# An embedding-interaction tower rebuilt on units of 128 samples, with plain fp32 matmuls

**Trace summary.** One profiled execution on the slowest core, in us unless ns is written; L12 is line 12 of the kernel. 1 busy time (PEld: TensorE's weight loads), 2 busy tenths in 40 slices (PEclk: granted clock), 3 DMA queues, 4 the chain that ended last, 5 costly groups with the idle time before them and its releaser, 6 DMA issues.

```text
span 660.5 us, 18873 instructions
## 1 busy us (share of the span) xinstructions
PE 570.0 (86%) x7419; PEld 465.0 (70%) x7419; DVE 469.7 (71%) x777; ACT 375.9 (57%) x1024; POOL 447.1 (68%) x453
## 2 busy tenths in 40 slices
PE   0378777878999989999999799999999899998886
PEld 0346555666778767887888687877788688886765
DVE  3766747877796847797778777796778677887430
ACT  1134737555666737676656666674666665776232
POOL 5777787877777877787877777777777776700000
PEclk9999968988999979999999999999999999999988
DMA  7541112131213131132213221313122221201100
GB/s 234 183 154 28 25 38 38 21 71 38 55 26 70 25 64 33 35 62 48 47 26 68 43 54 28 67 29 66 27 40 56 47 49 26 53 23 29 30 1 1
DMA packets 30753, 33.96 MB, mean 51 GB/s; under 512 B 10056, under 2 KB 23120, under 8 KB 30288
## 3 DMA queue, kind: packets, MB, share of 16 engines
q1 hardware_dynamic: 17344, 19.08, 12.0%
q0 software_dynamic: 13312, 13.66, 10.6%
q10 hardware_dynamic: 16, 0.01, 0.0%
HBM read 25.37 MB, written 0.01 MB: 38 GB/s over the span
## 4 chain that ended last, share of the span: by engine, by line
DMA 59%; issue 20%; POOL 10%; PE 7%; ACT 2%; DVE 1%; SPq 1%; POOLq 0%; DVEq 0%; ACTq 0%
DMA emb<-in_tables,idx 58%; POOL emb L262 9%; POOL idx L247 1%; PE bank_u L370 1%; PE bank_h L405 1%; PE bank_m L444 1%; PE bank_h L407 1%; PE bank_h L406 1%; PE bank_m L446 1%; PE bank_m L445 1%; SPq L302 0%; PE bank_m L432 0%; PE bank_z L394 0%; DVE ssum L899 0%; DMA zs<-zc 0%
## 5 line engine op out<-in xcount | busy, mean ns | idle before, releaser
L262 POOL DMA_INDIRECT emb<-in_tables,idx x416 | 437.3, 1051 | 128.1 <-DMA emb<-in_tables,idx 116.0
L370 PE MATMUL bank_u<-mix_w,emb 128*64 128x192 f32 (+4 forms) x1024 | 122.4, 306 | 0.4 <-ACT emb L702 0.4
L370 PEld LDWEIGHTS bank_u<-mix_w,emb 128*64 128x64 f32 x1024 | 97.1, 140 | 21.8 <-issue 11.3
L911 DVE TENSOR_TENSOR u_l<-bank_u,u_h 128x512 fp32r<-128x512 f32 x64 | 44.2, 690 | 91.7 <-ACT u_h L593 91.7
L702 ACT ACTIVATE emb<-emb,rstd 128x64 f32<-128x64 f32 x416 | 106.4, 339 | 0.0
L579 ACT COPY embt<-bank_t 128x512 f32<-128x512 f32 x64 | 34.0, 532 | 106.6 <-PE bank_t L347 106.6
L916 DVE TENSOR_TENSOR tt<-bank_y,biasc 128x512 f32<-128x512 f32 x128 | 81.0, 672 | 5.2 <-PE bank_y L383 5.1
L593 ACT CAST u_h<-bank_u 128x512 fp32r<-128x512 f32 x64 | 37.4, 585 | 83.0 <-PE bank_u L370 83.0
L899 DVE TENSOR_REDUCE ssum<-sq 128x32 f32<-128x1024 f32 x64 | 77.6, 1213 | 8.0 <-ACT sq L598 7.5
L906 DVE TENSOR_TENSOR tt<-tt,srs 128x1024 f32<-128x1024 f32 x64 | 78.5, 1226 | 2.2
L357 PE MATMUL bank_g<-gram_w,embt 128*128 128x128 f32 (+1 forms) x448 | 69.2, 298 | 8.6 <-ACT embt L579 5.0
(11 more groups left out here) (133 smaller groups left out, 967.7 us busy)
## 6 DMA issues: line engine op xcount, KB each, us to landing
emb<-in_tables,idx POOLq DMA_INDIRECT x416, 2.5
zs<-zc SPq DMA_DIRECT2D x64, 70.0 KB
zs<-zc SPq DMA_DIRECT2D x64, 42.0 KB
wfull<-in_wfull SPq DMA_DIRECT2D x1, 2048.0 KB, 9.8
dtx<-in_dense_pos SPq DMA_DIRECT2D x8, 256.0 KB, 3.6
dt_f<-in_dense SPq DMA_DIRECT2D x8, 256.0 KB
wz_f<-in_wrows SPq DMA_DIRECT2D x1, 1792.0 KB, 13.8
wfull<-in_w SPq DMA_DIRECT2D x1, 1280.0 KB, 5.7
```

The costliest lines, as they stand in the source:

```text
L262: pool.indirect_dma_start(emb[:, k, D * t:D * t + D], None, x_in["tables"], bass.IndirectOffsetOnAxis(ap=idx[:, k, t:t + 1], axis=0), engi ...
L370: mm = pe.matmul(bank_u[D * a:D * a + D, o:o + PR * cnt], emb[:, k, D * t:D * t + D], mix_w[:, t, :, :].rearrange("p s v -> p (s v)")[:, w ...
```

**Old kernel.**

| what | value |
|---|---|
| measured, median of 3 | 658.45 us |
| the profiled execution, its own time | 662.31 us |
| its span | 660.5 us |
| PE busy / weight loads | 570.0 us (86%) / 465.0 us (70%) |
| DVE busy | 469.7 us (71%) |
| ACT busy | 375.9 us (57%) |
| POOL busy | 447.1 us (68%) |
| 16 DMA engines, the gathers' queue | 10.6% |
| mean granted TensorE clock | 0.971 |

**Computes.**

```python
e = stack([tbl_f[ids[:, f]] for f in range(26)], axis=1)            # [2048, 26, 64]
x = layer_norm(dense @ Wd.T, gd, bd)                                # [B, 128]
y = layer_norm(einsum('bnd,ed->bne', e, Ws), gs, bs)                # [B, 26, 128]
y = layer_norm(einsum('bne,pn->bep', y, Wsi), gsi, bsi)             # [B, 128, 32]
T = concatenate([x[:, None, :], swapaxes(y, 1, 2)], axis=1)         # [B, 33, 128]
Zflat = einsum('bnd,bmd->bnm', T, T)[:, TRIL_I, TRIL_J]             # [B, 528]
z = layer_norm(Zflat @ Wl.T, gl, bl) * (arange(512) < 384)
h = concatenate([z, dense], axis=1)
h = maximum(h @ W_top1 + b_top1, 0)                                 # 512
h = maximum(h @ W_top2 + b_top2, 0)                                 # 256
return h @ W_top3                                                   # [B, 1]
```

**Modification.** The pipeline now goes over units of 128 samples, in 64 chunks of 32 samples, unrolled. Two blocks lie side by side in `emb`, so that one tile holds 128 columns: turn, gram and mix work on both at once. `project` multiplies two halves of 64 partitions, one for each block. `products` takes four samples together: 128 weights by 136 columns, of which the diagonal blocks are copied out, from two PSUM banks in three parts. Gram results go to the bank of the turned rows. All matmuls are plain fp32; the high and low parts are gone. The scaling of the gathered rows goes from ScalarE to VectorE. The index copies of GpSimd and its wait for the rows of three blocks earlier are gone; the wait for the report of the gather before stays.

```diff
+GROUPS = ((0, 4), (4, 8), (8, 12), (12, 13))
+PARTS = ((0, 8), (8, 13))
+QUADS = ((0, 3), (3, 6), (6, 8))
+A_AT, MIX_AT, PROJ_AT, PROD_AT = 0, 4, 5, 6
+MOVE_AT, FLAT_AT, NORM_AT, TURNZ_AT = 10, 11, 13, 13
+TOP1A_AT, TOP1B_AT, TOP2_AT, TOP3_AT = 18, 21, 22, 25
+def chunk(s, lag):
+    c = s - lag
+    return (c // 4, c % 4) if 0 <= c < 4 * NU else None
...
-            for n in range(NBLK):
-                gather(n)
+            for u in range(NU):
+                e = u % EB
+                for c, (t0, t1) in enumerate(GROUPS):
+                    after(pool, mixed, 4 * (u - EB) + min(c + 2, 4))
+                    for t in range(t0, t1):
+                        for a in range(2):
+                            col = 2 * TILES * u + 2 * t + a
+                            after(pool, made, col)
+                            pool.indirect_dma_start(
+                                emb[:, e, t, D * a:D * a + D], None, x_in["tables"],
+                                bass.IndirectOffsetOnAxis(ap=ids[:, col:col + 1], axis=0), engine_sem=made,
+                            ).then_inc(emb_in[e][c], 16)
...
+            def mix(u, h):
+                e = u % EB
+                pieces = mix_pieces(h)
...
+                for c, (t, lo, cnt) in enumerate(pieces):
+                    o = PR * (lo - GRP * h)
+                    w0 = PR * (lo - first_sample(t))
+                    mm = pe.matmul(
+                        bank_u[:, o:o + PR * cnt], emb[:, e, t, :],
+                        mix_w[:, t, :, :].rearrange("p s v -> p (s v)")[:, w0:w0 + PR * cnt],
+                        start=(c == 0), stop=(c == len(pieces) - 1), skip_group_check=True)
+                mm.then_inc(mixed, 1)
...
-                pe.matmul(y, r(proj_h[:, a, :]), r(u_h[:, q, :]), start=True, stop=False)
-                pe.matmul(y, r(proj_l[:, a, :]), r(u_h[:, q, :]), start=False, stop=False)
-                pe.matmul(y, r(proj_h[:, a, :]), r(u_l[:, q, :]), start=False, stop=True
-                          ).then_inc(projected, 1)
+            def project(u, h):
+                pe.wait_ge(u_ok, 4 * u + h + 1)
+                after(pe, y_ok, 2 * (4 * u + h))
                 for a in range(2):
+                    q = slice(D * a, D * a + D)
+                    mm = pe.matmul(bank_y[a][:, :], proj[q, :], us[q, h % 2, :], start=True, stop=True)
+                mm.then_inc(projected, 1)
...
-                for g in range(8):
-                    for j in range(4):
-                        b = 32 * q + 4 * g + j
-                        mm = pe.matmul(bank_z[PR * j:PR * j + PR, ZC * g:ZC * g + ZC],
-                                       tt[:, k, b, ZC - PR:ZC], tt[:, k, b, :], start=True, stop=True)
+                at = 12 * u + 3 * h + i
+                after(pe, zc_ok, at - 1)
+                q0, q1 = QUADS[i]
+                for q in range(q0, q1):
+                    o = 4 * ZC * (q - q0)
+                    quad = tt[:, u % 2, 8 * h + q, :, :].rearrange("p c j -> p (c j)")
+                    mm = pe.matmul(bank_z[at % 2][:, o:o + 4 * ZC], quad[:, 4 * C0:4 * ZC], quad,
+                                   start=True, stop=True)
...
                 for s in slots:
-                    zh, zl = z_h[:, a, s, :], z_l[:, a, s, :]
-                    pe.matmul(bank_h[:, :], r(zh), r(wz_h[:, s, :]), start=(s == 0), stop=False)
-                    pe.matmul(bank_h[:, :], r(zh), r(wz_l[:, s, :]), start=False, stop=False)
-                    mm = pe.matmul(bank_h[:, :], r(zl), r(wz_h[:, s, :]), start=False,
-                                   stop=(s == SLOTS - 1))
+                    mm = pe.matmul(bank_h[:, :], zr[:, s, :], wz[:, s, :],
+                                   start=(s == 0), stop=(s == SLOTS - 1))
...
+                for c in (2 * pair, 2 * pair + 1):
+                    for t in (3, 4, 0, 1, 2):
+                        rhs = zt[:, t, :] if t < 3 else dense[:, j % DB, t - 3, :]
+                        mm = pe.matmul(bank_m[:, SUP * (c % 2):SUP * (c % 2) + SUP],
+                                       w1[:, t, P * c:P * c + P], rhs, start=(t == 3), stop=(t == 2))
...
+                act.copy(zbig[:, u % 2, :, C0:CZ, g0:g0 + q1 - q0],
+                         bank_z[at % 2][:, 0:4 * ZC * (q1 - q0)].rearrange("p (g c j) -> p j c g", j=4, c=ZC)
+                         ).then_inc(zc_ok, 1)
...
-            def mixed_lo(n, q):
-                dve.wait_ge(uh_ok, 2 * n + q + 1)
-                TT(r(u_l[:, q, :]), bank_u[:, :], u_h[:, q, :], ALU.subtract).then_inc(ul_ok, 1)
...
+            def scale_e(u, p):
+                t0, t1 = PARTS[p]
+                c = slice(2 * t0, 2 * t1)
+                dve.wait_ge(std_ok, 2 * u + p + 1)
+                dve.reciprocal(rstd[:, c], std[:, c]).then_inc(rstd_ok, 1)
+                dve.wait_ge(rstd_ok, 2 * u + p + 1)
+                rows = emb[:, u % EB, t0:t1, :].rearrange("p t (a d) -> p (t a) d", a=2)
+                TT(rows, rows, rstd[:, c].unsqueeze(2).broadcast_to([P, 2 * (t1 - t0), D]), ALU.mult
+                   ).then_inc(scaled, 1)
...
+            for s in range(STEPS):
+                late(s)
+                now, mi, pj, pd = chunk(s, A_AT), chunk(s, MIX_AT), chunk(s, PROJ_AT), chunk(s, PROD_AT)
+                if pj:
+                    project(*pj)
+                if pd:
+                    products(*pd, 0)
+                if mi:
+                    mix(*mi)
+                if pd:
+                    products(*pd, 1)
+                if now:
+                    turn(*now)
...
+                if now:
+                    gram(*now)
+                if pd:
+                    products(*pd, 2)
```

More of the change, by code:

```diff
@@ L26 @@
 F32 = mybir.dt.float32
-F32R = mybir.dt.float32r
 I32 = mybir.dt.int32
@@ L43 @@
 EPS = 1e-5
+UNIT = 128
+NU = B // UNIT
 BLK = 64
 TILES = BLK * NS // P
-FIRST = 8
-NBLK = B // BLK
+COLS = 2 * D
 SUP = 256
@@ L53 @@
 C0 = 2
+CZ = C0 + ZC
 LOW = PR // 2
@@ L77, in mix_pieces, with unit, sup, dense_x_of @@
     return out
+A_AT, MIX_AT, PROJ_AT, PROD_AT = 0, 4, 5, 6
+MOVE_AT, FLAT_AT, NORM_AT, TURNZ_AT = 10, 11, 13, 13
+TOP1A_AT, TOP1B_AT, TOP2_AT, TOP3_AT = 18, 21, 22, 25
+STEPS = 8 * (NSUP - 1) + TOP3_AT + 1
+def chunk(s, lag):
+    c = s - lag
+    return (c // 4, c % 4) if 0 <= c < 4 * NU else None
+def unit(s, lag):
+    c = s - lag
+    return c // 4 if c >= 0 and c % 4 == 0 and c // 4 < NU else None
+def sup(s, lag):
+    c = s - lag
+    return c // 8 if c >= 0 and c % 8 == 0 and c // 8 < NSUP else None
+def dense_x_of(s):
+    return 0 if s == 0 else sup(s, 7) + 1 if sup(s, 7) is not None and sup(s, 7) + 1 < NSUP else None
+def turn_x_of(s):
+    return 0 if s == 1 else sup(s, 0) if sup(s, 0) else None
+def sum_x_of(s):
+    return 0 if s == 2 else sup(s, 1) if sup(s, 1) else None
 def dlrm(nc, x_in, out):
@@ L216, in dlrm @@
         stored = sem("stored")
         N_SMALL = 9
+        N_LATE = 7
         def after(eng, s, value):
-            if not isinstance(value, int) or value > 0:
+            if value > 0:
                 eng.wait_ge(s, value)
[L225 to L232, removed]
@@ L244, in _ @@
         def _(pool):
[L245 to L265, removed]
@@ L327, in _ @@
+            for s in range(STEPS):
+                u = unit(s, MOVE_AT)
+                if u is not None:
+                    move_products(u)
+                i = sup(s, TOP2_AT)
+                if i is not None and i + DB < NSUP:
+                    load_dense(i + DB)
             sp.wait_ge(stored, 16 * NSUP)
@@ new lines, in gram @@
+            def gram(u, k):
+                t0, t1 = GROUPS[k]
+                pe.wait_ge(embt_ok, 4 * u + k + 1)
+                for t in range(t0, t1):
+                    o = P * (t - t0)
+                    mm = pe.matmul(bank_t[:, o:o + P], embt[:, k % 2, o:o + P], gram_w[:, :],
+                                   start=True, stop=True)
+                mm.then_inc(grammed, 1)
+            def mix(u, h):
+                e = u % EB
+                pieces = mix_pieces(h)
+                last = 0 if pieces[-1][0] < PARTS[0][1] else 1
+                if u == 0 and h == 0:
+                    pe.wait_ge(pre_v, 9)
+                pe.wait_ge(scaled, 2 * u + last + 1)
+                after(pe, u_ok, 4 * u + h)
+                for c, (t, lo, cnt) in enumerate(pieces):
[6 more added lines that the diff above has]
+                mm.then_inc(mixed, 1)
@@ new lines, in _ @@
+            for s in range(STEPS):
+                late(s)
[10 more added lines that the diff above has]
+                    turn(*now)
+                u = unit(s, FLAT_AT)
+                if u is not None:
+                    flat(u, range(0, 4))
+                u = unit(s, FLAT_AT + 1)
+                if u is not None:
+                    flat(u, range(4, SLOTS))
+                j = sup(s, TOP1A_AT)
+                if j is not None:
+                    top1(j, 0)
+                j = sup(s, TOP1B_AT)
+                if j is not None:
```

(174 more changed lines are left out.)

920 lines of the change are left out of this document (269 added, 651 removed).

**Predicted.** The prediction took TensorE, at 37 to 39 us per 128 samples against the gathers' 35.3, as the only bound: about 108 us for three units, 505 for thirteen, 85 of drain, together 698; predicted 700 us, range 665 to 735.

**After the run.** Change in run time: +7.0%.

The changed kernel takes 704.49 us, median of 10 runs (702.02 to 706.43), beside 658.37 us for the kernel before: a ratio of 1.0704, 95% interval 1.0677 to 1.0731. It is 46 us slower. The profiled execution took 710.0 us, with a span of 708.2 us and a granted clock of 0.964. It is the longest of the twelve executions on record, 5.5 us above the median, so a difference of a few us between this trace and another can be the execution's and not the kernel's.

What follows compares the result with a forecast made beforehand.

Steps and rivals of the forecast that it cites:

- TensorE becomes the only bound: In the loop, TensorE at 37 to 39 us per 128 samples exceeds the gathers' 35.3 us and alone sets the pace.
- VectorE lies off the path: Work taken off VectorE (the low parts), like ScalarE's row scaling, was claimed not to affect the time; no size given.
- its drain: After the loop, some six chunks, one move, flat and the top layers in turn: about 85 us, as long as now.
- What the kernel before is bound by: Gathers and TensorE bound it side by side: 35.3 us of gathers, about 33 us of TensorE per 128 samples.
- TensorE's new load: TensorE per 128 samples in the changed loop, after all added and saved matmul time: 37 to 39 us.
- wide products: Products on TensorE per 32 samples: 64 small instructions taking 0.73 us become 16 full ones taking 2.2 us.
- the mix: Mix on TensorE per 32 samples: 16 instructions taking 1.83 us become 8 with full weights taking 1.1 us.
- a 512-column fp32 matmul: On TensorE, plain fp32 over 512 columns takes 0.85 to 0.95 us, where a set of three passes takes 0.75 us.
- The projection: On TensorE, six passes become plain fp32; with flat and both top layers this adds 2 to 4 us per 128 samples.
- the way to the other side: 64-row projections overlap, wide products run near 0.07 us each, gathers alone bound the loop: about 640 us; faster given 0.08.
- 505 us for the last thirteen of the sixteen units: Loop after the first three units: thirteen units of 37.5 us, less top layers missing at first, with a few waits.

**Why the prediction was right, and where it was not.**

The forecast was 700 us, 665 to 735; the kernel takes 704.5 us. The direction and the size were right. Two of its steps failed, that TensorE becomes the only bound with the gathers as they are, and that VectorE lies off the path; and its drain was too short. That the sum still came within 7 us of the measured time is in part luck.

**What the kernel before is bound by.** The forecast had the gathers at 35.3 us per 128 samples and TensorE at 33 us just behind. The gathers' ends are 36.1 us apart. With 56 needless waits put among the gathers, and nothing else changed, the kernel before went from 660.3 to 681.3 us. The step that the gathers bound it, with TensorE close behind, held.

**TensorE's new load.** The forecast said 37 to 39 us per 128 samples. With the gathers out of its way (one wait for the mixes per unit) TensorE went at 37.2 us, and at 36.7 us with a cheaper reduce on VectorE besides. Both are above the 36.1 us of before. In the first of these two kernels what the forecast said of the loop does hold, and it took 694.9 us. The terms: wide products 2.2 us forecast per 32 samples and 2.0 measured; the mix 1.1 and 1.09; a 512-column fp32 matmul 0.85 to 0.95 and 0.86. The projection was mis-sized: two matmuls, 1.7 to 1.9 us forecast, took 1.06 us, since they use different halves of the rows and run partly at the same time: the trace has an instruction of one half start 7 ns after that of the other. It had been named only as the way to the other side. The Trainium skill, TensorEngine Tiling (Array Packing), section Key Properties, says that tiles operate independently of each other. The trace agrees: four instructions of 512 columns took 1.06 us, and 0.43 us each with all 128 rows.

**The first step that failed: that TensorE becomes the only bound and the gathers stay as they are.** In the changed kernel TensorE turns the last gathered rows of a unit at a nearly constant distance behind their gathers, 8 us at the third unit and 9.5 us at the last, and both need 38.5 us per unit. The gathers themselves got slower, for two reasons:

- Each unit has four waits for mixes that are long done. A gather with such a wait has 0.77 us of idle time before it and not 0.30: 52 times 0.47 us, 24 us. This is more than the 12.9 us that the dropped index copies give back. With one wait per unit the time fell to 694.9 us, and no further, because TensorE's 37.2 us came next.
- A gather that starts while VectorE runs an instruction with both inputs in SBUF ends 0.82 us after that instruction, where this is later than its usual end, 0.95 us after its start. There are 91 such gathers, and they take 1.51 us on average; the other 325 take 0.95 us. All gathers together took 445 us, 8 us more than before, when 87 such gathers took 1.44 us. How long they are held depends on how the two engines' operations happen to fall. When only the order in which VectorE reads the squares was changed (so that it adds up the wrong ones), which made its reduce 1.22 us and not 2.00, such gathers took 1.32 us, all gathers 425 us, they ended 20 us earlier, and the kernel took 686.9 us. With one wait per unit they took 427 us. The Trainium skill, SBUF — State Buffer, section Who interferes with whom, says that a VectorE instruction with two SBUF inputs contends with a GpSimd instruction that reads SBUF; the trace agrees in which gathers are long and which are not, as gathers that start in a one-input reduce or in an operation with one input in PSUM take 0.95 us. No run isolated the port itself.

**The second: that VectorE lies off the path.** The forecast counted only what was taken off it. But the scaling of the gathered rows, which it now does in ScalarE's place, holds 30 gathers for 11 us in all; the low parts, which it no longer does, held 21 gathers for 12 us before. The new layout, four samples interleaved, makes the sum of squares read with a stride of four: 2.00 us, 64 times, and 1.22 us when read in order. The Trainium skill, SBUF — State Buffer, section Door 1: The DMA port swizzle, states cachelines of 16 bytes, with a penalty for each access that goes to a new one; a stride of four fp32 numbers is 16 bytes, and the trace agrees in the direction.

**The drain.** The forecast took 85 us, as long as now. From the last gather it was 81 us before and 102 us after: 7 us of it because TensorE's last turn lags by 9.5 us and not by 2.8, and the rest after that turn, 78.6 and 92.7 us. It is work more than waiting: TensorE is busy for 67.3 of 81.4 us in the drain before and for 86.1 of 102.2 us after, so 19 us more busy and 2 us more idle. Counted from each instruction's start to the next one's, the products take 11.6 of these 19 us (4.3 us for six chunks of 32 samples before, 15.9 us for a little over seven after), the first top layer 5.6, the interaction layer 3.4, and all else together 2 us less. The granted clock in the drain was 0.956 before and 0.933 after; that can be up to 3 us of it, an estimate from the two (0.067 of 102.2 us less 0.044 of 81.4 us). With products of one sample per matmul and the reduce in order the drain was 93.6 us, at a granted clock of 0.961. With one wait per unit besides, the gathers ended at 577 us, 2 us earlier than before the change, and the run took 678.8 us, all of its 20 us behind the gathers; its drain of 101.0 us had a granted clock of 0.899. The last unit's interaction layer takes 7.8 us in plain fp32 and took 6.5 us in three fp32r passes, with granted clocks of 0.78 and 0.74. After, and its first and last instruction before:

```profile
674.30 7.97 PE L380 MATMUL bank_h<-wz,zr 128*128 128x512 f32 x14 [3.94 <-ACT zr L558]
...
628.84 0.48 PE L405 MATMUL bank_h<-wz_h,z_h 128*128 128x512 f32 x1 [2.44 <-DVE z_l L988]
635.08 0.39 PE L407 MATMUL bank_h<-wz_h,z_l 128*128 128x512 f32 x1
```

No run puts back the three fp32r passes or the smaller unit, so their shares are read from the timeline and not shown by an experiment.

**The main cause, then.** 27 of the 48 us between the two profiled spans are the gather stream, whose pace went from 36.1 to 38.5 us per 128 samples over satisfied waits and longer gathers; 21 us are TensorE's longer drain. Behind the first stands the second bound, TensorE at 36.7 to 37.2 us, to which the wide products add most by the timeline. Their 2.0 us per 32 samples took the place of 0.73 to 0.84 us: a matmul of 136 columns with full weights is two instructions of 0.126 us and computes sixteen 32 x 34 blocks of which four are used, while four small ones ran side by side. What the width is worth in the kernel's time is much less, as the gathers hide most of it. With one wait per unit and the squares read in order, wide products took 685.4 us and narrow ones (one sample per matmul, as before the change) 678.8 us, 6.6 us less, though at a lower granted clock. With four waits the narrow products took 687.3 us, no less than wide ones with the reduce in order, 686.9 us.

The errors met. The forecast's 505 us for the last thirteen of the sixteen units are 13 times 37.5, 487.5 us, and some 17 us of waits, for which it gave no row; in the trace they are 500.5 us, 13 times the 38.5 us of the gathers and not of TensorE. Its 85 us of drain are 102 us.

**What to carry to other kernels.**

When two engines stand within a few per cent of each other, price both in the new kernel, the one that is "not touched" too: count its waits, and look at what the other engines will run when its instructions start. To see which of two engines leads, follow the distance between them over the loop: constant means that the first sets the pace, growing means that the second does. A busy share of 95% did not make TensorE the bound in the kernel before.

Before four small matmuls are joined into a full one for fewer instructions, look at how close together the small ones start: 64 in 0.73 us left nothing to win, and the full ones cost 6.6 us of the kernel's time once the gathers no longer hid them.

**What the hardware showed that was not expected.**

- A wait that is already satisfied costs GpSimd 0.47 us ahead of a gather when the gather has another wait too: 0.77 us of idle time before it and not 0.30. It is the same in both kernels.
- A gather takes 0.95 us, unless it starts while VectorE runs an instruction with both inputs in SBUF: then it ends 0.82 us after that instruction, if that is later. In the changed kernel that is up to 1.96 us; in the kernel before, beside a subtraction of 2.8 us, it was 3.14 us.
- Two fp32 projections with 64 rows each, on different halves, take 1.06 us for 4 instructions of 512 columns. With 128 rows such an instruction takes 0.43 us, four of them 1.72 us.
- Three fp32r passes of 512 columns take 0.80 us at the start of a group and 0.70 us, 0.23 each, behind others; one plain fp32 matmul takes 0.86 us.
- A mix of eight full-weight instructions takes 1.27 us between products with 32 columns of weights, and 1.09 us between full ones.
